# A decoder layer on one core: context and weight loads issued in smaller pieces, one per step

**Trace summary.** One profiled execution on the slowest core, in us unless ns is written; L12 is line 12 of the kernel. 1 busy time (PEld: TensorE's weight loads), 2 busy tenths in 40 slices (PEclk: granted clock), 3 DMA queues, 4 the chain that ended last, 5 costly groups with the idle time before them and its releaser, 6 DMA issues.

```text
span 243.5 us, 4183 instructions
## 1 busy us (share of the span) xinstructions
PE 230.0 (94%) x1454; PEld 160.6 (66%) x1454; DVE 153.6 (63%) x561; ACT 119.5 (49%) x199; POOL 36.1 (15%) x61
## 2 busy tenths in 40 slices
PE   8799999999998979999999998899999999999994
PEld 3367657677766757655776454688888777767771
DVE  2689389996775687687571358986645655343323
ACT  2036576666849636662597370843643223323230
POOL 3330000372222224221220221000000010000000
PEclk9999999999999997999999999999999999999999
DMA  5999200001650460346000054000000000020002
GB/s 155 393 401 405 87 0 1 1 3 48 241 182 1 119 232 0 91 133 245 3 2 2 0 191 156 1 3 0 0 1 3 0 0 3 0 89 0 0 3 86
DMA packets 8981, 19.97 MB, mean 82 GB/s; under 512 B 1056, under 2 KB 1440, under 8 KB 8960
## 3 DMA queue, kind: packets, MB, share of 16 engines
q1 hardware_dynamic: 8384, 19.60, 22.7%
q10 hardware_dynamic: 576, 0.10, 0.2%
HBM read 18.58 MB, written 1.05 MB: 81 GB/s over the span
## 4 chain that ended last, share of the span: by engine, by line
PE 81%; DVE 7%; DMA 5%; issue 2%; ACT 2%; POOL 1%; DVEq 0%; SPq 0%; ACTq 0%; POOLq 0%
PE ps L1193 16%; PE ps L1208 8%; PE ps L1032 7%; PE ps L1058 7%; PE ps L1131 6%; PE ps L1084 6%; PE ps L1019 4%; PE ps L1040 4%; PE ps L1286 3%; PE ps L1300 3%; PE ps L1146 3%; PE ps L1115 3%; PE ps L1257 3%; DMA raw<-up_dram 2%; PE ps L1250 2%
## 5 line engine op out<-in xcount | busy, mean ns | idle before, releaser
L912 DVE CUSTOM_DVE_ANT_0 ps<-ps,maskf 128x128 f32<-128x128 f32 (+1 forms) x128 | 41.1, 397 | 3.0 <-PE ps L1250 3.0
L492 POOL TENSOR_SCALAR_AFFINE_SELECT prob<-prob 128x512 f32<-128x512 f32 x32 | 20.1, 651 | 94.1 <-ACT prob L688 94.1
L688 ACT ACTIVATE prob<-ps 128x1536 f32<-128x1536 f32 x16 | 23.2, 1451 | 16.4 <-PE ps L1289 16.4
L1032 PE MATMUL ps<-wqkv,xnT 128*128 128x512 f32 (+1 forms) x64 | 22.3, 493 | 0.7 <-ACT xnT L509 0.7
L576 ACT CAST in_hi<-inter 128x256 f16<-128x256 f32 (+1 forms) x22 | 8.9, 406 | 24.0 <-DVE inter L874 24.0
L1193 PE MATMUL ps<-h_hi,gate_q 128*128 128x256 f16 (+1 forms) x88 | 20.4, 273 | 0.0
L1193 PE MATMUL ps<-h_lo,up_q 128*128 128x256 f16 (+1 forms) x88 | 20.4, 273 | 0.0
L1193 PE MATMUL ps<-h_lo,gate_q 128*128 128x256 f16 (+1 forms) x88 | 20.4, 273 | 0.0
L1193 PE MATMUL ps<-h_hi,up_q 128*128 128x256 f16 (+1 forms) x88 | 20.4, 272 | 0.0
L874 DVE TENSOR_TENSOR inter<-gate_s,ps 128x256 f32<-128x256 f32 (+1 forms) x22 | 9.2, 420 | 16.4 <-PE ps L1193 15.4
L912 DVE DVE_READ_ACCUMULATOR2_ANT mx<- 128x1 f32 x128 | 18.5, 145 | 0.0
(11 more groups left out here) (161 smaller groups left out, 468.4 us busy)
## 6 DMA issues: line engine op xcount, KB each, us to landing
raw<-gate_dram SPq DMA_DIRECT2D x1, 2752.0 KB, 17.2
raw<-up_dram SPq DMA_DIRECT2D x4, 688.0 KB, 4.9
ctxT<-ctxT_dram SPq DMA_DIRECT2D x2, 1024.0 KB, 5.9
ctx_n<-ctx_dram SPq DMA_DIRECT2D x2, 1024.0 KB, 8.7
wqkv<-wqkv_dram SPq DMA_DIRECT2D x4, 384.0 KB, 6.3
raw<-down_dram SPq DMA_DIRECT2D x2, 768.0 KB, 4.6
x<-x_dram SPq DMA_DIRECT2D x4, 256.0 KB, 5.8
xwq<-xwq_dram SPq DMA_DIRECT2D x1, 1024.0 KB, 9.1
```

Source lines behind the costliest of these rows:

```text
L492: nc.gpsimd.affine_select(out=v, in_=v, compare_op=ALU.is_ge, fill=0.0, base=0, pattern=[[0, GROUP], [1, P]], channel_multiplier=-1).then_ ...
L688: nc.scalar.activation(prob[:, i % 2, :], ps[:, 3:6, :].rearrange("p a b -> p (a b)"), ACT.Exp, scale=DH ** -0.5).then_inc(exp_done, 1)
L912: nc.vector.tensor_tensor_reduce(scores, scores, mask, 1.0, LOWEST, ALU.add, ALU.max, to).then_inc(max_done, 1)
L1032: mm = nc.tensor.matmul(out, xnT[:, k, t * P:(t + 1) * P], wqkv[:, k, lo:hi], start=(k == 0), stop=(k == KD - 1))
```

**Old kernel.**

| | before |
|---|---|
| median time of 3 runs | 246.92 us (246.51 to 247.06) |
| time of the profiled execution | 245.21 us |
| its span | 243.5 us |
| TensorE matmul busy | 230.0 us (94%) |
| VectorE / ScalarE / GpSimd busy | 153.6 / 119.5 / 36.1 us |
| mean granted TensorE clock | 0.991 |
| up weights: 4 loads of 688 KB | 4.9 us from issue to landing (median) |
| context: 4 loads of 1024 KB | 5.9 us (transposed) and 8.7 us (plain) |
| down weights: loads of 768, 512 and 192 KB | 4.6, 4.5 and 5.1 us |

**Reference program.**

```
x = x + attn(layernorm(x), Wq, Wk, Wv, Wo)              # causal, softmax over 256 keys, 32 heads
h = layernorm(x)
Q, K = h @ xWq.T + bq, ctx @ xWk.T + bk                 # ctx: 2 x 512 x 512
x = x + softmax(Q @ K.T / sqrt(512)) @ ctx

def bitlinear(x, w):
    scale = mean(abs(w))
    return x @ (round(clip(w / (scale + 1e-5), -1, 1)) * scale).T
h = layernorm(x)
x = x + bitlinear(bitlinear(h, w_gate) * bitlinear(h, w_up), w_down)   # inner size 1376
```

**Patch.** The two loads of the first batch's context (transposed and plain, 1 MB each), issued together after the maxima of group 8, become eight of 256 KB, one after the maxima of each of the groups 8 to 15. The four loads of the up weights move from two after group 4 and two after group 5 to one after each of the groups 4 to 7, and each gets a semaphore that the sum over its chunk waits for; before, the first sum waited for all four. The down weights move from groups 11 and 12 (two each) to 11, 12 and 13 (one, one, and two with the last piece). The second batch's context is loaded as before.

```
+        up_in = [sem(f"up_in{k}") for k in range(KD)]
...
-        UP_LOADS, CTX_LOAD, DOWN_LOADS = {4: (0, 1), 5: (2, 3)}, 8, {11: (0, 1), 12: (2, 3)}
+        UP_LOADS, CTX_LOAD, DOWN_LOADS = {4: (0,), 5: (1,), 6: (2,), 7: (3,)}, 8, {11: (0,), 12: (1,), 13: (2, 3)}
...
                 if i == CTX_LOAD:
                     for n in range(2 * NST, TT * NST):
                         wait_side(sp, "st", n)
-                    load_context(0)
+                if CTX_LOAD <= i < CTX_LOAD + KD:
+                    k = i - CTX_LOAD
+                    sp.dma_start(ctxT[0][:, k, :], ctxT_d[0, k * P:(k + 1) * P, :]).then_inc(ctxT_in[0], 16)
+                if CTX_LOAD + KD <= i < CTX_LOAD + KD + PT:
+                    k = i - CTX_LOAD - KD
+                    sp.dma_start(ctx_n[0][:, k, :], ctx_d[0, k * P:(k + 1) * P, :]).then_inc(ctx_in[0], 16)
                 if i in UP_LOADS:
                     for k in UP_LOADS[i]:
                         sp.wait_ge(tern_ready, k + 1)
-                        sp.dma_start(raw_k[:, k, :], up_d[k * P:(k + 1) * P, :]).then_inc(raw_in, 16)
+                        sp.dma_start(raw_k[:, k, :], up_d[k * P:(k + 1) * P, :]).then_inc(up_in[k], 16)
...
             def sum_abs(w, c):
                 rows, at, n = chunks(w)[c]
-                if c == 0:
-                    act.wait_ge(raw_in, 16 * [1, 1 + KD, 2 + 2 * KD][w])
-                    if w == 1:
-                        act.wait_ge(rope_read, 2 * TT)
+                if w == 1:
+                    act.wait_ge(up_in[c], 16)
+                elif c == 0:
+                    act.wait_ge(raw_in, 16 * (1 if w == 0 else 2 + KD))
+                if w == 1 and c == 0:
+                    act.wait_ge(rope_read, 2 * TT)
...
-                        pe.wait_ge(ctxT_in[b], 16)
+                        pe.wait_ge(ctxT_in[b], 16 if b else 16 * KD)
...
-                        pe.wait_ge(ctx_in[t // 2], 16)
+                        pe.wait_ge(ctx_in[t // 2], 16 if t >= 2 else 16 * PT)
```

More of the change, by code:

```diff
@@ L402, in _ @@
             sp.dma_start(wo[:, :, :], wo_d.rearrange("(k p) n -> p k n", p=P)).then_inc(wo_in, 16)
[L404 to L408, removed]
             def place_maxima(i):
@@ L440, in _ @@
             sp.wait_ge(sT_ps, NG)
-            load_context(1)
+            sp.dma_start(ctxT[1][:, :, :], ctxT_d[1].rearrange("(k p) n -> p k n", p=P)).then_inc(ctxT_in[1], 16)
+            sp.dma_start(ctx_n[1][:, :, :], ctx_d[1].rearrange("(k p) n -> p k n", p=P)).then_inc(ctx_in[1], 16)
             for t in range(TT):
```

**Forecast.** TensorE was taken to set the pace in steps 7 to 16 (94% busy); 1.3 (up weights) + 1.5 (maxima behind context) + 0.7 (clock) = 3.5 us saved, giving 243.4 us, range 241.8 to 246.1.

**Outcome.** The kernel now needs 1.4% less time.

| | before | after |
|---|---|---|
| median of 6 runs each | 246.71 us (244.84 to 247.06) | 243.46 us (242.32 to 246.63) |
| ratio after / before | | 0.986 (95% interval 0.9816 to 0.9905) |
| time of the profiled execution | 245.21 us | 242.62 us |
| its span | 243.5 us | 240.8 us |
| TensorE matmul busy | 230.0 us | 228.3 us |

The kernel is 3.25 us faster by the medians.

What follows compares the result with a forecast made beforehand.

Steps and rivals of the forecast that it cites:

- The wait for the up weights: Step 7: the first sum waits for all four chunks and TensorE idles behind it; with per-chunk semaphores 1.3 us goes.
- The copy behind the context: Step 11: maxima of step 9 queue behind 2 MB of context; behind one 256 KB piece, TensorE's 1.5 us idle goes.
- The lower clock: Right after the step 11 idle: slow TensorE costs roughly 1.5 us; half a chance it goes too, counted 0.7 us.
- The down weights: Last three pieces leave after step 14 begins, land near 122 before sums at 123.5; strongest way to slower, nothing counted.
- the bad case: Last down weights land 3 us later and the low clock moves: waits eat the gain, 247.6 us; slower given 0.06.

**Why the prediction was right, and which term of it was not.**

The prediction was 243.4 us (241.8 to 246.1), faster; measured were 243.46 us against 246.71 us, ratio 0.986 (0.9816 to 0.9905).

**The main cause.** The change takes away two idle times of TensorE, which sets the pace, and with them a stretch in which TensorE ran at half its clock. In the two profiled executions the work between two successive groups became 1.57 us shorter in step 8 (the wait of the sums for the up weights in step 7), 1.53 us in step 11 (the copy of the maxima behind 2 MB of context) and 1.53 us in step 12 (the half clock), and 1.54 us longer in step 16. That is 3.1 us; the kernel after reached step 2 0.44 us later, and the spans differ by 2.7 us. The context part is the larger: alone it took the kernel from 246.02 to 243.19 us (ratio 0.9907), the up part alone to 244.87 us (0.9952, interval 0.9904 to 1.0001). Both together, with the down weights issued as before, gave 240.53 us: by the medians 5.5 us, against 4.0 us for the two one by one.

**The wait for the up weights: 1.3 us forecast, 1.57 us measured, as argued.** The first of four sums waited for all four chunks. A kernel with only a semaphore for each chunk, and the loads issued when they were before, has the same 4.84 us in step 8 as the changed kernel, where the kernel before has 6.41. The spreading of the up loads over four steps changed no step's time.

**The copy behind the context: 1.5 us forecast, 1.53 us measured, as argued.** The maxima travel in two copies of 2 KB; the second, issued at 85.53, landed at 90.24, because it stood in one queue with 2 MB issued at 81.47 and 81.91. With the context in two whole loads of 1 MB, one step apart, and the down weights issued as before, the kernel took 240.51 us, the same as with eight pieces (240.53 us). So the cause is how much stands in front of one small copy; into how many loads that is cut makes no difference. Whether a queue of its own would have spared the copy was not tried. The Trainium skill, in "DMA: Bandwidth & Descriptors", section "Queues, rings and completion order", says that each DMA engine consumes the entries of a ring in their order; the 4.71 us of this 2 KB copy agree.

**The lower clock: given half a chance, 0.7 us; it was worth the whole 1.5 us in the trace.** Behind the idle time the granted clock was 0.50, that is 1.2 GHz, from 93 to 95 us, and 1.0 (2.4 GHz) there in the kernel after. The forecast had not decided whether the idle time causes it. It does: 1.80 us of idle time put in by hand, with the DMA engines 0.08 busy or less during it, made the kernel with both parts and the down weights issued as before take 245.36 instead of 240.53 us, with half clock for over 6 us from 0.6 us behind it on. What it costs is not fixed. It was 1.53 us in the profiled kernel before, and 3.1 us with the idle time put in by hand and in the kernel with the up part alone, there behind an idle time of only 1.1 us. The repeats show the same: kernel before, by mean granted clock, took 243.38 us at 1.0, 244.26 to 245.32 at 0.991 or 0.992, 246.27 to 247.23 at 0.984 to 0.986, and 247.80 to 250.18 at 0.973 to 0.978. Only 1 of those 13 was free of a dip, so the forecast's 0.7 us was too low a mean. The changed kernel was not free of dips either: its own new idle time is left, and 4 of its 6 runs had a mean clock below 1.0, the profiled one not. By the trace the idle times gave 3.1 us and took 1.54 us, which leaves about half of the 3.25 us between the medians to the clock. What decides in one execution whether a dip comes and how long it lasts stays open. The Trainium skill, in "TensorE: Matmul & The Clock Gate", section "HAM oscillation — how this bites in real kernels", describes a kernel whose waits for DMA bring the throttle back again and again; the runs here agree. The waits it describes last 3 to 5 us; here 1.0 to 1.8 us were enough, and a wait for another engine did it as well.

**The down weights: the step that failed.** The forecast saw the danger, that the last down weights leave only after step 14 begins, but gave it to the other side and counted nothing in the sum, since the load would "land by my estimate near 122" while the sums started at 123.5. Both figures stood on the timeline of the kernel before, but the sums were about to move 4 us earlier with everything else, and the load was not placed well against the step: the three pieces were issued from 113.47 to 114.46, behind a context piece at 112.97, and that is nearly 3 us after the step began, because SyncE first waited for the maxima of that step and copied them. The last piece landed 7.30 us after its issue. The step's last matmul by key started at 111.08 in the kernel after and at 115.28 before: the forecast thus had the load land 6.7 us behind it and the sums start 8.2 us behind it, and the load landed 10.7 us behind it. ScalarE was ready for the sums 8.3 us behind it, so the user was placed well and the load was not. Of the load's size a row of the page before gave a sign: the context loads, 2 MB issued in one go, take 8.7 us to land, or about 240 GB/s (2.1 MB in 8.7 us), and the 1,728 KB here, the context piece included, took 8.8 us from first issue to landing. The last 2.3 us of that no row before foretold. Two stretches of the kernel after (us; length, busy time of PE, PEld, DVE, ACT, POOL with counts; granted clock, DMA share, GB/s):

```profile
118.00:119.00 1.00, 1.00 (x6) 0.88 (x5) 0.07 (x1) 1.00 (x3) 0.55 (x1) 1.00 1.06 408
...
120.00:121.00 1.00, 1.00 (x8) 0.67 (x6) 0.93 (x3) 0.00 (x0) 0.12 (x1) 1.00 0.07 25
```

The load ran at about 400 GB/s until some 119.4 us, and then at about 25 GB/s, with 0.07 of the sixteen DMA engines' time, until it landed at 121.8. The 2.4 us that ScalarE waited are nearly all in this tail; what made it stays open. With only the issue of the down weights put back, the time was 240.53 us (0.9828, interval 0.978 to 0.9875), 2.9 us under the changed kernel, and the range of its runs shrank to 1.0 us. The 247.6 us that the forecast gave for the bad case has no working in it: the load did make ScalarE wait, and it cost 1.54 us in the trace.

So the total agreed partly by luck: in the trace the clock gave 0.8 us more than counted and the wait for the up weights 0.3 us more, and the down weights took 1.5 us that was not in the sum.

**What to carry to other kernels.**

A small copy on the critical path must not stand in one queue behind bulk loads that land later than the copy is needed; here 1 MB in front was free and 2 MB were not. Count the bytes issued between one copy and the next; splitting them further brought nothing. A wait for several chunks should be one semaphore per chunk, in the order of their use. When a load is moved later, place it against the step that uses it, from its issue (after all that its issuing engine waits for) to its landing by a measured row of the same size, and remember that the user moves too.

**What the runs showed of the hardware that was not expected.**

- An idle time of TensorE cost more than itself: 1.80 us of it, with hardly any data moving, cost 5.0 us in the trace (1.9 us, and 3.1 us at half clock) and 4.8 us by the medians.
- Idle time and dip are not in proportion: behind 1.1 us (up part alone) the clock was low for more than 6 us, behind 1.5 us (kernel before) for about 3 us, and in the changed kernel's profile 1.5 us of idle time in step 15 was followed by no dip at all.
- The kernels with no such idle time in the loop repeat closely (239.99 to 241.02 us in 6 runs, 240.32 to 240.93 us in 4), while 13 runs of the kernel before spread over 6.8 us (243.38 to 250.18 us). In these kernels a wide spread of the times was itself a sign of an idle time of TensorE.
- A load can end in a long tail: the last down weights came at about 400 GB/s, and then at about 25 GB/s for the last 2.3 us before they had landed.
